# A four-layer graph network on one core: per-edge one-hots of the attention passes made on ScalarE, and the first pass's messages as four products

## The chip, the cores and the metric

The kernel runs on one core of one Trainium2 chip. The metric is the device time of one execution in microseconds; the time before is the median of three runs. TensorE (PE), VectorE (DVE), ScalarE (ACT), GpSimd (POOL) and SyncE (SP) run their own instruction streams and wait for each other through semaphores. Here POOL does little but issue gathers (indirect DMAs), and SP issues the plain DMAs.

## The reference, cut to what matters

Four graph layers run one after the other on 3125 nodes with 128 features and 53125 edges, which are sorted by destination: a one-head attention layer, a layer with eight relation matrices, two graph convolutions with a norm, and two four-head transformer convolutions. All of the message passing is "gather rows by source, weight them, sum them by destination". The attention layers weight by a softmax over the edges of a node:

```
e = jax.nn.leaky_relu(s_i[tgt] + s_j[src], negative_slope=NEG_SLOPE)
m = jax.ops.segment_max(e, tgt, num_segments=N)
ex = jnp.exp(e - m[tgt])
denom = jax.ops.segment_sum(ex, tgt, num_segments=N)
out = jax.ops.segment_sum(wx_src[src] * (ex / denom[tgt])[:, None], tgt, num_segments=N)
...
alpha = jnp.einsum('ehc,ehc->eh', q[dst], kj) / jnp.sqrt(jnp.asarray(C, x.dtype))
msg = (vj * w[..., None]).reshape(-1, H * C)
out = jax.ops.segment_sum(msg, dst, num_segments=n)
```

All data of the edges is float32.

## The kernel before, in words

The edges are cut into tiles of 128 (one edge for each partition), four tiles make a group (`TPG`), eight groups a chunk (`GPC`); there are 13 chunks and 104 groups. Six passes go over all groups: an attention pass with one head ("first pass", table `gat_rows`), three linear passes (`linear`, tables `relation_rows` and `gcn_rows`) and two attention passes with four heads ("key-value passes", table `key_value_rows`).

In each pass POOL issues four indirect DMAs for a group, one for each tile, into `gathered_rows`. In the attention passes this is a ring of 24 groups (first pass) or 15 (key-value passes): from then on POOL waits, ahead of each group, until DVE has made the messages of the group that held the slot (`msg_ready`).

An attention pass is a loop of steps, written out by hand on each engine. At step s:
- PE (`attention` of the tensor block) expands the queries of group s+1 to its edges with a one-hot matrix (`expand`, into `QX`), and then sums the messages of group s-12 to their nodes (`node_sums`): it clears a PSUM bank, multiplies the four tiles of `messages` by the one-hots by edge (`edge_node_onehot`, `Sb`, three groups deep) into `NU`, and the softmax factors by the same one-hots into `MTB`.
- ACT makes the other one-hots, which `expand` reads, four groups ahead (`targets`: Square, then Relu), copies a query term (`edge_terms`), and once per chunk, at the chunk's third step, takes the exponentials (`exponentials`).
- DVE adds `NU` and `MTB` of group s-13 to the sums in SBUF (`add_sums`), multiplies queries and keys of group s (`products`, L706, key-value passes alone; `head_sums`, L883, a step later), and makes the messages of group s-11 (`messages`) and, just behind them, that group's one-hots: both are tensor_tensor instructions of 128x512 with both inputs in SBUF.

Once per chunk a chain of short steps finds the segment maxima: DVE scores, a PE transpose, DVE scans (L931, L932), PE, DVE row scans, PE, DVE maxima (L951), PE, DVE `below_maxima`, ACT exponentials (L635), DVE `factors`. It is spread over the first three steps of the chunk, so that the messages of those steps stand behind its parts in DVE's program order.

A linear pass is simpler: DVE makes the one-hots by edge (the same tensor_tensor instruction, with no messages beside it) and adds sums; PE multiplies gathered rows by the one-hots.

DVE helpers record L706 for every tensor_tensor, and PE's `mm` records L1142, so rows are told apart by their tiles.

## Time and profile before

| | us |
|---|---|
| median of 3 runs | 4524.96 (4511.15 to 4550.44) |
| the profiled execution, its own time | 4557.78 |
| its span, first to last instruction | 4556.0 |
| POOL busy | 2642.1 (58%) |
| PE busy | 2200.5 (48%) |
| DVE busy | 1860.5 (41%) |
| ACT busy | 588.8 (13%) |

Busy time is the union of an engine's instructions; waiting, semaphores and the issue of plain DMAs do not count. A POOL gather row is the time in which GpSimd prepares an indirect DMA, not the time of the transfer. The profiled execution is 0.7% longer than the median of the runs. "Remote" in a waiting column means that the semaphore rose at a time for which the profile has no instruction's end beside it. Of the six passes, the first runs from about 130 to 880 us, the linear ones from 985 to 1580, 1640 to 2232 and 2272 to 2870, and the key-value ones from about 2953 to 3735 and from about 3800 to 4540; between them the node rows are normalised and multiplied by weights.

### The profile page before, as it was taken

The numbers are of one execution on the slowest core, as the hardware profiler recorded it, in microseconds if no ns is written. First come the engines' busy times: TensorE is split into PE (matmuls) and PEld (weight loads), VectorE is DVE, ScalarE is ACT, GpSimd is POOL, SyncE is SP. The second block draws the span as 40 slices with busy tenths as digits, with TensorE's granted clock in tenths as the row PEclk, the third lists the DMA queues.
The fourth block names the chain that finished last, engine by engine and source line by source line (L and its number), as shares of the span: only waits on it lengthen the run. The fifth ranks groups of instructions, "written<-read, shape, count | busy, mean of one in ns | idle before, by whom it ended". The sixth has DMA issues, their size and how long they took to land.

```text
span 4556.0 us, 43873 instructions
## 1 busy us (share of the span) xinstructions
PE 2200.5 (48%) x12256; PEld 1749.8 (38%) x12460; DVE 1860.5 (41%) x3953; ACT 588.8 (13%) x1289; POOL 2642.1 (58%) x2561
## 2 busy tenths in 40 slices
PE   2157766872333343223422233536655682666666
PEld 1145545632233332222322233225544462544445
DVE  4024544731222222212312222326665581666658
ACT  1122212130000010000100000212222211222220
POOL 0646666026666546667466666156666635766763
PEclk9987777875555665555655555658887795878777
DMA  3222322031111111111111111244544424544541
GB/s 71 66 52 62 67 60 64 15 133 45 47 47 46 40 45 44 47 46 48 42 47 47 45 48 45 64 128 137 142 137 135 134 63 130 145 140 135 144 133 45
DMA packets 345055, 356.71 MB, mean 78 GB/s; under 512 B 125614, under 2 KB 267637, under 8 KB 344821
## 3 DMA queue, kind: packets, MB, share of 16 engines
q0 software_dynamic: 93184, 219.12, 16.9%
q1 hardware_dynamic: 245494, 132.86, 11.0%
q10 hardware_dynamic: 6148, 1.93, 0.3%
q8 instruction: 114, 1.87, 0.2%
q14 instruction: 115, 0.94, 0.1%
HBM read 323.81 MB, written 30.05 MB: 78 GB/s over the span
## 4 chain that ended last, share of the span: by engine, by line
another core or an unknown queue 37%; PE 25%; DVE 17%; issue 12%; SPq 4%; ACT 2%; DMA 1%; POOL 1%; DVEq 1%; ACTq 0%; POOLq 0%
PE NU L1142 11%; PE QX L1142 8%; DVE sums_transposed L706 5%; PE MTB L1142 5%; SPq L397 3%; DVE extra_sums_transposed L706 2%; DVE messages L706 2%; DVE query_key_products L706 2%; DVE edge_node_onehot L706 1%; DVE scan_scores L883 1%; PE MID L1142 1%; POOL gathered_rows L469 1%; DVE gathered_rows L706 0%; DVEq L706 0%
## 5 line engine op out<-in xcount | busy, mean ns | idle before, releaser
L455 POOL DMA_INDIRECT gathered_rows<-key_value_rows,src_index x832 | 930.2, 1118 | 571.3 <-DVE messages L706 263.3
L469 POOL DMA_INDIRECT gathered_rows<-gcn_rows,src_index x832 | 804.5, 967 | 476.5 <-issue 242.3
L706 DVE TENSOR_TENSOR sums_transposed<-sums_transposed,NU 128x512 f32 x624 | 425.3, 682 | 1544.4 <-remote 1257.6
L1142 PE MATMUL NU<-start_penalty,zero_weights 128*128 128x512 bf16 x420 | 211.1, 503 | 951.7 <-DVE sums_transposed L706 787.4
L455 POOL DMA_INDIRECT gathered_rows<-gat_rows,src_index x416 | 445.6, 1071 | 363.3 <-issue 123.5
L1142 PE MATMUL NU<-gathered_rows 128*128 128x128 f32 x2496 | 485.3, 359 | 281.0 <-DVE sums_transposed L706 159.9
L1142 PEld LDWEIGHTS NU<-start_penalty,zero_weights 128*128 128x128 bf16 x624 | 77.6, 124 | 1243.0 <-DVE sums_transposed L706 975.1
L469 POOL DMA_INDIRECT gathered_rows<-relation_rows,src_relation_index x416 | 402.0, 966 | 211.5 <-issue 122.9
L1142 PEld LDWEIGHTS NU<-gathered_rows 128*128 128x128 f32 x2496 | 482.5, 272 | 53.5 <-issue 32.6
L1142 PEld LDWEIGHTS NU<-edge_node_onehot,messages 128*128 128x128 f32 x2496 | 387.7, 221 | 34.2 <-issue 16.1
L1142 PE MATMUL NU<-edge_node_onehot,messages 128*128 128x128 f32 x2496 | 387.0, 304 | 27.6 <-issue 20.4
L1142 PE MATMUL MTB<-edge_node_onehot,edge_factors 128*8 128x128 f32 (+1 forms) x2496 | 361.6, 293 | 0.0
L1142 PE MATMUL QX<-query_window,node_edge_onehot 128*128 128x132 f32 (+1 forms) x1248 | 202.9, 304 | 189.5 <-issue 111.0
L618 ACT ACTIVATE window_distance<-dst_in_window_row,minus_partition 128x512 bf16<-128x512 bf16 x312 | 225.2, 722 | 487.3 <-remote 283.1
L1142 PEld LDWEIGHTS MTB<-edge_node_onehot,edge_factors 128*8 128x8 f32 (+1 forms) x2496 | 238.2, 95 | 101.1 <-issue 16.6
L706 DVE TENSOR_TENSOR extra_sums_transposed<-extra_sums_transposed,MTB 8x512 f32 (+1 forms) x312 | 209.7, 672 | 127.2 <-remote 58.4
L1142 PEld LDWEIGHTS QX<-query_window,node_edge_onehot 128*128 128x128 f32 x1248 | 177.2, 218 | 218.9 <-issue 200.9
L1142 PE MATMUL QX<-query_window,relation_weights 128*128 128x132 f32 x832 | 164.5, 359 | 109.7 <-issue 87.1
L706 DVE TENSOR_TENSOR gathered_rows<-iota_window,dst_in_window_by_edge 128x512 f32<-128x512 f32 x312 | 212.9, 685 | 6.1 <-DMA relation_rows<-gathered_rows 6.1
L706 DVE TENSOR_TENSOR edge_node_onehot<-iota_window,dst_in_window_by_edge 128x512 f32<-128x512 f32 x312 | 210.3, 674 | 0.0
L706 DVE TENSOR_TENSOR messages<-gathered_rows,edge_factors 128x512 f32<-128x512 f32 x312 | 210.1, 673 | 0.0
L706 DVE TENSOR_TENSOR query_key_products<-QX,gathered_rows 128x512 f32<-128x512 f32 x208 | 140.2, 674 | 170.7 <-remote 109.8
(250 smaller groups left out, 2289.4 us busy)
## 6 DMA issues: line engine op xcount, KB each, us to landing
query_window<-query_rows SPq DMA_DIRECT2D x832, 66.0 KB
dst_in_window_row<-dst_in_window SPq DMA_DIRECT2D x156, 256.0 KB
gathered_rows<-gcn_rows,src_index POOLq DMA_INDIRECT x832
gathered_rows<-key_value_rows,src_index POOLq DMA_INDIRECT x832
relation_rows<-gathered_rows SPq DMA_DIRECT2D x25, 512.0 KB, 2.6
gathered_rows<-gat_rows,src_index POOLq DMA_INDIRECT x416
query_window<-gat_target_scores SPq DMA_DIRECT2D x416, 2.0 KB
gathered_rows<-relation_rows,src_relation_index POOLq DMA_INDIRECT x416
```

The costliest lines, as they stand in the source:

```text
L397: sp.dma_start(qwin[:, s % QS, t, 0:a["ww"]], a["win"][ds(bases[t], P), :]).then_inc(qwin_in[s % QS], 16)
L455: pool.indirect_dma_start(out=rows_of(a, s)[:, t, :], out_offset=None, in_=a["table"], in_offset=bass.IndirectOffsetOnAxis(ap=srcI[:, TPG ...
L469: pool.indirect_dma_start(out=lrows[:, TPG * (K % LRING) + t, :], out_offset=None, in_=p["table"], in_offset=bass.IndirectOffsetOnAxis(ap= ...
L618: own.step(act.activation(STa[:, s % 2, :], drow_sb[:, half, q:q + TPG * P], ACT.Square, bias=neg_iota_p[:]))
L706: return dve.tensor_tensor(o, x, y, op)
L883: d.step(dve.tensor_reduce(alphax[:, :, TPG * g:TPG * g + TPG].rearrange("p h t -> p t h"), prod[:, s % 2, :].rearrange("p (t h d) -> p t ...
L1142: return pe.matmul(o, l, r, start=start, stop=stop)
```

## The change

In the attention passes DVE no longer makes the one-hots by edge. ACT makes them, in a new function `edge_onehots`: four Square instructions of 128x128, (j - dst)^2 with the destination as a bias for each partition, and then one Relu of 128x512, relu(1 - x), in place. ACT does so at step s for group s-10, between `edge_terms(s)` and `targets(s+4)`; from the fourth group on it first waits until PE has finished with the buffer (`ex_ready`). PE now waits for `msg_ready` as well as `s_ready` ahead of `node_sums`. In the first pass the messages are four tensor_scalar instructions of 128x128, each with a factor for each partition, instead of one tensor_tensor of 128x512. The linear passes keep their one-hots on DVE.

```
--- before.py
+++ after.py
@@ -562,6 +562,14 @@
                 act.mul(bq[q][:, 3 * D:3 * D + 4], QXf[0][:, 520 + 4 * q:524 + 4 * q], SC)
             act.copy(facs[:], neg_iota_p[:].broadcast_to([P, 2])).then_inc(S["wprep_done"], 1)
 
+            def edge_onehots(to, s):
+
+                for t in range(TPG):
+                    last = act.activation(to[:, t, :], iota_j[:], ACT.Square, bias=dstP[:, TPG * s + t:TPG * s + t + 1], scale=-1.0)
+                own.step(last)
+                act.wait_ge(own.sem, own.value())
+                act.activation(to, to, ACT.Relu, bias=1.0, scale=-1.0).then_inc(S["s_ready"], 1)
+
             def deviations(m, j):
 
                 s, e = BATCH[j]
@@ -640,9 +648,14 @@
 
                 for s in range(TS):
                     targets(s)
-                for s in range(NG + 3):
+                for s in range(NG + LAG - 2):
                     if s < NG:
                         edge_terms(s)
+                    u = s + 2 - LAG
+                    if 0 <= u < NG:
+                        if u >= SBN:
+                            act.wait_ge(S["ex_ready"], b + u - SBN + 1)
+                        edge_onehots(Sb[:, u % SBN], u)
                     if s + TS < NG:
                         targets(s + TS)
                     c, r = divmod(s - GPC, GPC)
@@ -902,10 +915,13 @@
                     g = s % GPC
                     v = rows_of(a, s)[:, :, a["v0"]:a["v0"] + D].rearrange("p t (h d) -> p t h d", h=H)
                     f = pe8[:, s // GPC % 2, 0:H, TPG * g:TPG * g + TPG].rearrange("p h t -> p t h").unsqueeze(3).broadcast_to([P, TPG, H, D // H])
-                    tt(msg[:, s % 2].rearrange("p t (h d) -> p t h d", h=H), v, f, ALU.mult).then_inc(S["msg_ready"], 1)
-                    tt(Sb[:, s % SBN], iota_j[:].unsqueeze(1).broadcast_to([P, TPG, P]),
-                       dstP[:, TPG * s:TPG * s + TPG].unsqueeze(2).broadcast_to([P, TPG, P]),
-                       ALU.is_equal).then_inc(S["s_ready"], 1)
+                    if L3:
+                        last = tt(msg[:, s % 2].rearrange("p t (h d) -> p t h d", h=H), v, f, ALU.mult)
+                    else:
+                        for t in range(TPG):
+                            last = dve.tensor_scalar(msg[:, s % 2, t, :], v[:, t, 0, :],
+                                                     pe8[:, s // GPC % 2, 0, TPG * g + t:TPG * g + t + 1], None, ALU.mult)
+                    last.then_inc(S["msg_ready"], 1)
 
                 def self_scores(c):
                     return QXf[c % 2][:, 0:4 * TPC].rearrange("p (t w) -> p t w", w=4)
@@ -1293,6 +1309,7 @@
 
                     c, g = divmod(s, GPC)
                     off = offsets(s, f"off_{k}")
+                    pe.wait_ge(S["msg_ready"], b + s + 1)
                     pe.wait_ge(S["s_ready"], sb0 + s + 1)
                     clear(NU[s % 2], P)
                     for t in range(TPG):
```

Three places show how the instructions move. First ACT, in a key-value pass, at the third step of a chunk, where the exponentials stand (`edge_factors<-scores_below_max`); `window_distance` and the tile behind it are `targets`. Before:

```order
L629 COPY query_edge_term<-QX 128x4x4 [waits k_used,expand_done]
L618 ACTIVATE window_distance<-dst_in_window_row,minus_partition 128x512 [waits drow_in1]
L620 ACTIVATE relation_weights<-window_distance 128x512 [waits act_own]
L635 ACTIVATE edge_factors<-scores_below_max 128x128 [waits am_ready]
L637 ACTIVATE rescale_factors<-MID 128x1 [waits fac_psum]
L639 ACTIVATE rescale_factors<-MID 8x1
L629 COPY query_edge_term<-QX 128x4x4 [waits k_used,expand_done]
```

With the change:

```order
L637 COPY query_edge_term<-QX 128x4x4 [waits k_used,expand_done]
L568 ACTIVATE edge_node_onehot<-iota_window,dst_in_window_by_edge 128x128 [waits ex_ready]
L568 ACTIVATE edge_node_onehot<-iota_window,dst_in_window_by_edge 128x128 x3
L571 ACTIVATE edge_node_onehot<-edge_node_onehot 128x512 [waits act_own]
L626 ACTIVATE window_distance<-dst_in_window_row,minus_partition 128x512 [waits drow_in1]
L628 ACTIVATE relation_weights<-window_distance 128x512 [waits act_own]
L643 ACTIVATE edge_factors<-scores_below_max 128x128 [waits am_ready]
L645 ACTIVATE rescale_factors<-MID 128x1 [waits fac_psum]
L647 ACTIVATE rescale_factors<-MID 8x1
L637 COPY query_edge_term<-QX 128x4x4 [waits k_used,expand_done]
```

Four Squares and a Relu, with a wait for `ex_ready`, now stand between the copy of the query term and the targets, and so ahead of the exponentials.

Second DVE at the same place of the program: the messages of the third step, the factors of the chunk, and the next step up to its messages. Before:

```order
L706 TENSOR_TENSOR messages<-gathered_rows,edge_factors 128x512
L706 TENSOR_TENSOR edge_node_onehot<-iota_window,dst_in_window_by_edge 128x512
L706 TENSOR_TENSOR edge_factors<-edge_factors,edge_weight_by_edge 128x128 [waits p_ready]
L883 TENSOR_REDUCE scan_scores<-query_key_products 128x4x4 [waits k_used]
L706 ISA [waits nu_ready]
L706 TENSOR_TENSOR sums_transposed<-sums_transposed,NU 128x512
L706 REGISTER_ALU [waits ex_ready]
L706 TENSOR_TENSOR extra_sums_transposed<-extra_sums_transposed,MTB 8x512
L706 TENSOR_TENSOR query_key_products<-QX,gathered_rows 128x512 [waits gathered12,expand_done]
L706 TENSOR_TENSOR messages<-gathered_rows,edge_factors 128x512
```

With the change:

```order
L719 TENSOR_TENSOR messages<-gathered_rows,edge_factors 128x512
L719 TENSOR_TENSOR edge_factors<-edge_factors,edge_weight_by_edge 128x128 [waits p_ready]
L896 TENSOR_REDUCE scan_scores<-query_key_products 128x4x4 [waits k_used]
L719 ISA [waits nu_ready]
L719 TENSOR_TENSOR sums_transposed<-sums_transposed,NU 128x512
L719 REGISTER_ALU [waits ex_ready]
L719 TENSOR_TENSOR extra_sums_transposed<-extra_sums_transposed,MTB 8x512
L719 TENSOR_TENSOR query_key_products<-QX,gathered_rows 128x512 [waits gathered12,expand_done]
L719 TENSOR_TENSOR messages<-gathered_rows,edge_factors 128x512
```

The one-hots are gone from between the messages and the factors, which wait for the exponentials (`p_ready`).

Third DVE in the first pass, one step and the head of the next. Before:

```order
L706 TENSOR_TENSOR sums_transposed<-sums_transposed,NU 128x512
L706 REGISTER_ALU [waits ex_ready]
L706 TENSOR_TENSOR extra_sums_transposed<-extra_sums_transposed,MTB 3x512
L706 TENSOR_TENSOR messages<-gathered_rows,edge_factors 128x512
L706 TENSOR_TENSOR edge_node_onehot<-iota_window,dst_in_window_by_edge 128x512
L706 ISA [waits ex_used,nu_ready]
L706 TENSOR_TENSOR sums_transposed<-sums_transposed,NU 128x512
```

With the change:

```order
L719 TENSOR_TENSOR sums_transposed<-sums_transposed,NU 128x512
L719 REGISTER_ALU [waits ex_ready]
L719 TENSOR_TENSOR extra_sums_transposed<-extra_sums_transposed,MTB 3x512
L922 TENSOR_SCALAR messages<-gathered_rows,edge_factors 128x128 x4
L719 ISA [waits ex_used,nu_ready]
L719 TENSOR_TENSOR sums_transposed<-sums_transposed,NU 128x512
L719 REGISTER_ALU [waits ex_ready]
```

Two tensor_tensor instructions have become four tensor_scalar ones, with the signal to POOL and PE on the fourth.

## Rows read from the trace of the kernel before

**Rows 1.** The page, busy us (share of the span) xinstructions of each engine

```profile
PE 2200.5 (48%) x12256; PEld 1749.8 (38%) x12460; DVE 1860.5 (41%) x3953; ACT 588.8 (13%) x1289; POOL 2642.1 (58%) x2561
```

**Rows 2.** The page, the chain that ended last, share of the span by engine

```profile
another core or an unknown queue 37%; PE 25%; DVE 17%; issue 12%; SPq 4%; ACT 2%; DMA 1%; POOL 1%; DVEq 1%; ACTq 0%; POOLq 0%
```

**Rows 3.** Stretches (us): length, PE, PEld, DVE, ACT, POOL busy, clock, DMA, GB/s

```profile
235.00:818.00 583.00, 376.85 (x2233) 295.67 (x2274) 254.57 (x571) 122.13 (x209) 366.63 (x333) 0.76 0.27 60
818.00:880.00 62.00, 57.33 (x407) 44.05 (x413) 48.40 (x109) 12.78 (x23) 0.22 (x1) 0.93 0.09 17
1640.00:2232.00 592.00, 175.06 (x870) 154.39 (x886) 129.65 (x204) 0.00 (x0) 402.75 (x416) 0.58 0.16 46
3063.00:3675.00 612.00, 379.36 (x2468) 305.97 (x2515) 382.06 (x766) 131.01 (x302) 409.39 (x356) 0.80 0.48 135
```

**Rows 4.** Groups of lines: POOL gathers, xcount | busy, mean ns | idle before

```profile
L455 POOL DMA_INDIRECT gathered_rows<-key_value_rows,src_index x832 | 930.2, 1118 | 571.3 <-DVE messages L706 263.3 <-issue 248.0 <-DMA query_rows<-gathered_rows 60.0
L469 POOL DMA_INDIRECT gathered_rows<-gcn_rows,src_index x832 | 804.5, 967 | 476.5 <-issue 242.3 <-remote 127.4 <-DMA gcn_rows<-gathered_rows 106.5
...
L455 POOL DMA_INDIRECT gathered_rows<-gat_rows,src_index x416 | 445.6, 1071 | 363.3 <-issue 123.5 <-DMA gat_target_scores<-gathered_rows 122.0 <-DVE messages L706 117.9
```

**Rows 5.** The waits of POOL: us in total, times, longest

```profile
POOL gathered_rows L455 <- DVE messages L706: 381.2, 62, 35.8
```

**Rows 6.** Time order, key-value pass: start, us, engine, what [idle before]

```profile
3262.50 0.95 POOL L455 DMA_INDIRECT gathered_rows<-key_value_rows,src_index  x1 [0.30 <-issue]
...
3282.76 0.67 DVE L706 TENSOR_TENSOR messages<-gathered_rows,edge_factors 128x512 f32<-128x512 f32 x1
3282.83 2.03 POOL L455 DMA_INDIRECT gathered_rows<-key_value_rows,src_index  x1 [0.30 <-issue]
...
3283.36 0.67 DVE L706 TENSOR_TENSOR edge_node_onehot<-iota_window,dst_in_window_by_edge 128x512 f32<-128x512 f32 x1
```

**Rows 7.** The same in a linear pass

```profile
1820.97 0.94 POOL L469 DMA_INDIRECT gathered_rows<-gcn_rows,src_index  x1 [0.30 <-issue]
1821.30 0.68 DVE L706 TENSOR_TENSOR gathered_rows<-iota_window,dst_in_window_by_edge 128x512 f32<-128x512 f32 x1
```

**Rows 8.** The same, key-value pass, where POOL waits for messages

```profile
3316.70 0.42 DVE L931 TENSOR_TENSOR_SCAN forward_max<-start_penalty,MID 128x128 f32<-128x128 bf16 x1 [9.17 <-remote]
...
3321.20 0.67 DVE L706 TENSOR_TENSOR messages<-gathered_rows,edge_factors 128x512 f32<-128x512 f32 x1
...
3322.14 1.16 POOL L455 DMA_INDIRECT gathered_rows<-key_value_rows,src_index  x1 [8.14 <-DVE messages L706]
...
3328.38 0.67 DVE L706 TENSOR_TENSOR messages<-gathered_rows,edge_factors 128x512 f32<-128x512 f32 x1
...
3329.32 1.36 POOL L455 DMA_INDIRECT gathered_rows<-key_value_rows,src_index  x1 [2.26 <-DVE messages L706]
```

**Rows 9.** Groups of DVE lines: xcount | busy, mean ns

```profile
L706 DVE TENSOR_TENSOR edge_node_onehot<-iota_window,dst_in_window_by_edge 128x512 f32<-128x512 f32 x312 | 210.3, 674 | 0.0
L706 DVE TENSOR_TENSOR messages<-gathered_rows,edge_factors 128x512 f32<-128x512 f32 x312 | 210.1, 673 | 0.0
...
L762 DVE TENSOR_SCALAR relation_weights<-query_key_products,relation_coefficients 128x128 f32<-128x128 f32 x8 | 1.5, 263 | 0.0
```

**Rows 10.** Groups of ACT lines: xcount | busy, mean ns | idle before

```profile
L618 ACT ACTIVATE window_distance<-dst_in_window_row,minus_partition 128x512 bf16<-128x512 bf16 x312 | 225.2, 722 | 487.3 <-remote 283.1 <-PE QX L1142 99.2 <-issue 81.4
...
L620 ACT ACTIVATE node_edge_onehot<-window_distance 128x512 f32<-128x512 bf16 x156 | 98.2, 630 | 5.0
...
L576 ACT ACTIVATE normed_block<-x_rows,minus_mean_scaled,inverse_deviation 128x128 f32<-128x128 f32 x100 | 48.9, 492 | 14.4 <-DVE minus_mean_scaled L789 13.8 <-PE MTB L1180 0.2
...
L594 ACT ACTIVATE gathered_rows<-QX,inverse_root_degree 128x128 f32<-128x128 f32 x38 | 13.7, 361 | 9.4 <-PE QX L1142 9.4
```

**Rows 11.** Time order, the exponentials and the factors of a chunk

```profile
3273.13 0.29 ACT L635 ACTIVATE edge_factors<-scores_below_max 128x128 f32<-128x128 f32 x1
...
3273.60 0.27 DVE L706 TENSOR_TENSOR edge_factors<-edge_factors,edge_weight_by_edge 128x128 f32<-128x128 f32 x1
```

## The prediction

> **What bounds the kernel now.** I read the page first. No engine is near full: POOL 58%, PE 48%, DVE 41%, ACT 13% [rows 1]. The chain of waits puts 37% on semaphores whose releaser the trace does not show and 25% on PE [rows 2]; that is a list of who was late, not yet of what would help. So I took stretches. Inside an attention pass POOL is busy 367 of 583 and 409 of 612 us; in a linear pass, with half the PE and DVE work, 403 of 592 [rows 3]. Passes with very different arithmetic take nearly the same time, and what they share is 416 gathers each. The time order shows why: an undisturbed gather takes 0.95 us and the next begins 0.30 us after it [rows 6], so a group of four costs 4 x 1.25 = 5.0 us and 104 groups 520 us, most of a pass. Only the end of a pass, after the last gather, is PE's (57.3 of 62 us) [rows 3].
>
> The groups of lines then show what the attention passes have of their own. The same gather takes 967 ns in the linear passes, 1071 in the first pass, 1118 in the key-value passes [rows 4]. One gather of 2.03 us lies beside the messages and, back to back, the one-hots on DVE, two instructions with both inputs in SBUF [rows 6]; one beside a single one-hot in a linear pass takes 0.94 [rows 7]. Walking over all gathers I find the excess where such DVE instructions follow each other, and next to none beside one alone. The reader is to see that DVE is not short of time but takes time from POOL.
>
> POOL also waits for messages: 381.2 us, 62 times [rows 5]; 24 of these are in the first pass, and of 38 in the key-value passes half are about 8 us and half under 3. One of each kind is shown [rows 8]. The long one begins with a PE result that DVE sees 9.17 us late (no instruction's end beside it), in the chunk's chain of maxima. The one-hots stand behind the messages, so they are not in that wait, but in the interval to the next messages.
>
> **The change, part by part.** One-hots on DVE: 312 x 674 ns = 210.3 us go [rows 9]; beside them nothing waits directly, so their worth is what they cost others.
>
> A. Key-value gathers. Without the second instruction of the pair a gather should be near the linear 967, which also has one such DVE instruction for each group. The bounds are no gain (0) and 832 x (1118 - 967) = 125.6 us [rows 4]. I take 985: an eighth of the excess is left for the chunk's scans and maxima, which still follow each other on DVE; 832 x 0.133 = **-110.7 us**. I choose near the upper end because it is nearest to the case in rows 7.
>
> The Trainium skill, page "SBUF — State Buffer", section "Who interferes with whom", says that a tensor_tensor with two SBUF inputs holds only the read side of the port that DVE shares with GpSimd, and infers that descriptors, which are written, are not held up by it. By that rule A and B would be nothing and the sum some 11 us of cost. The 2.03 us in rows 6 speaks against it here.
>
> B. First-pass gathers. The pair is replaced by four products, of which each reads one tensor and a factor for each partition. Bounds: 0 and 416 x (1071 - 967) = 43.3 us [rows 4]. The trace has no such run of four beside gathers, so I take the middle, 1019: 416 x 0.052 = **-21.6 us**.
>
> C. ACT. Each step gains four Squares, between 0.36 and 0.49 us each, and one Relu of 0.63 [rows 10]: 2.07 to 2.6 us. With the targets' 0.72 + 0.63 a step is 3.4 to 4.0 us of ACT, below POOL's 5.0, so ACT does not become the pace. Behind the new work (and behind its wait for PE) stand the targets, which are four steps ahead of their use and have that as cover, and once per chunk the exponentials. Those now end at 3273.42, and DVE takes the factors at 3273.60 [rows 11], straight behind the one-hots. With 2.1 us more on ACT and DVE there 0.6 earlier, DVE stands some 2.4 us; with the messages' 0.67 ahead of that and the factors, the scores, two sums and the products (about 2.6) behind, the next messages come 5.7 us after the last, where POOL needs 5.0. Each of 26 key-value chunks then loses 0.7: **+18 us**. Bounds: 0 (DVE's next step waits for late PE sums anyway) and 26 x 2.4 = 62. PE's added wait for messages costs nothing: the one-hots it waited for stood behind them. The one-hots issue no DMAs, and are moved past nothing on POOL or SP.
>
> D. The waits under 3 us in the key-value passes: the interval between two messages loses a one-hot, 19 x 0.6 = **-11 us**; bounds 0 and 11, since a wait can shift to the next late PE result.
>
> E. Four products: the tensor_scalar of 128x128 has eight rows in 1.5 us, so four take about 0.84 us (an estimate from their starts), against 0.67 [rows 9]: 24 waits of the first pass x 0.17 = **+4 us**. Bounds: 4 x 0.263 - 0.67 = 0.38 each, 9 us, and 0.
>
> At the ends of the passes PE is the bound, so nothing is won there.
>
> Sum: -110.7 - 21.6 + 18 - 11 + 4 = -121 us, so 4557.8 becomes 4436.5. The profiled execution is 0.7% above the median, and at that ratio (0.9928) the median 4525 becomes **4404**. One percent (45 us) is about what a measurement of this kernel tells from no change.
>
> **The rivals.**
> 1. Forecast, chance 0.55: 4345 to 4450. Low: A and B at their upper ends, D, and nothing for C and E, 4557.8 - 180 = 4378, or 4346, taken as 4345. High: C at 62, 4480, or 4448, taken as 4450.
> 2. The freed POOL time turns into waiting, 0.22. POOL only reaches the end of its ring earlier and stands longer for messages that a late PE result holds [rows 8]. For it: 37% of the chain is such lateness [rows 2]. Against it: in the trace these late signals come 2.6 to 2.9 us after POOL stops, in the waits I followed, so an earlier stop should bring them earlier. With a quarter of A and B kept, 33 + 11 - 18 - 4 = 22 us, about 4503 (4450 to 4530).
> 3. The four products hold POOL up as much as the pair did, 0.08: B is nothing, the rest stands: 4458, or 4426. For it: they occupy DVE for 0.84 us without a break. Against it: none of them has a second tensor.
> The Trainium skill, the same section, says that a tensor_scalar in DVE's two-port mode shuts GpSimd out of the shared port for the whole instruction. By that, rival 3 holds; no row here shows it.
> 4. Slower, 0.13: the exponentials behind ACT's one-hots decide every chunk. ACT is in order, and a late PE signal that frees the one-hots' buffer then also holds the exponentials, then DVE's factors, then all that stands behind them. It decides if the stretch from the exponentials to the next messages is what POOL waits for, that is, if the gathers' excess was inside waits anyway (A and B nothing). Price: 39 chunks x 2.4 = 94, less D: 4641, or about 4608. Against it: after these factors DVE has spare time before POOL needs the next slot in most chunks.
> The Trainium skill, page "ScalarE: Activation LUTs", section "Rules for kernel authors", says to put relu and the like on VectorE, where they run up to about three times faster. By rows 9 and 10 that is 0.67 against 2.07 to 2.6 us, which is this rival if ACT's time is on the path.
> 5. Gathers stay as they are because the excess has another cause, 0.02: about 4525 to 4536.
>
> **How the numbers follow.** The likeliest is 4404. The range 4345 to 4520 holds rivals 1 and 3 and most of 2 and leaves out 4, 5 and the ends, about 2 in 10. Faster by over 1% (below 4480): 0.55 + 0.08 + about a quarter of rival 2 = 0.68. Within 1%: the rest of 2 and rival 5, 0.18. Slower: 0.14, rival 4 and a little for what I have not seen.
>
> **What would show it.** A: the mean of the key-value gather falls from 1118 to 970 to 1000, and the passes shorten by about 55 us each, with the idle time behind messages near 263 us in those passes, as before [rows 4]. Rival 2: the gather falls and the waits grow by as much. B or rival 3: the first pass's gather at 1019, or still at 1071 or over. C or 4: a row of factors with 2 to 3 us of idle time ahead, released by the exponentials, and messages more than 5 us apart behind it. ACT's busy time should be near 588.8 + 312 x 2.1 to 2.6. What would make it wrong above all is a gather whose length does not follow DVE's pairs.

## The result and the profile after

The changed kernel takes 4640.16 us (median of 10 runs, 4625.58 to 4662.03); the kernel before, on the same chip, 4528.86 us (10 runs, 4511.15 to 4550.44). The ratio is 1.0242 (95% interval 1.0216 to 1.0269): slower by 2.4%, where a gain of 2.7% was forecast. The profiled execution has a span of 4618.0 us against 4556.0, 62 us more.

The engines' busy times, from the profile's page of the changed kernel (columns as in [rows 1]):

```profile
PE 2314.3 (50%) x12256; PEld 1826.8 (40%) x12460; DVE 1697.7 (37%) x3953; ACT 1145.8 (25%) x2849; POOL 2472.2 (54%) x2561
```

POOL lost 169.9 us of work against [rows 1] and DVE 162.8; PE, its weight loads and ACT grew. Still the kernel is longer. The gathers, by groups of lines (as [rows 4]):

```profile
L455 POOL DMA_INDIRECT gathered_rows<-key_value_rows,src_index x832 | 806.1, 969 | 716.3 <-DVE messages L719 411.7 <-issue 245.2 <-DMA query_rows<-gathered_rows 59.4
L469 POOL DMA_INDIRECT gathered_rows<-gcn_rows,src_index x832 | 804.2, 967 | 476.6 <-issue 246.8 <-remote 129.2 <-DMA gcn_rows<-gathered_rows 100.2
...
L455 POOL DMA_INDIRECT gathered_rows<-gat_rows,src_index x416 | 396.3, 953 | 442.7 <-DVE messages L922 206.9 <-DMA gat_target_scores<-gathered_rows 121.0 <-issue 114.9
```

Every gather is now as short as in the linear passes: 1118 has become 969, 1071 has become 953 [rows 4]. The wait for messages beside it went the other way: 263.3 to 411.7 us and 117.9 to 206.9. The waits of POOL alone (as [rows 5]):

```profile
POOL gathered_rows L455 <- DVE messages L719: 411.7, 88, 36.7
...
POOL gathered_rows L455 <- DVE messages L922: 206.9, 45, 30.9
```

133 waits of 618.6 us stand against 62 of 381.2 [rows 5], 237 us more: about the 173 us that the attention passes' gathers saved (930.2 + 445.6 against 806.1 + 396.3) plus the 62 us of the loss.

How one such wait comes about, in time order in a key-value pass of the changed kernel, first DVE:

```profile
3264.34 0.67 DVE L719 TENSOR_TENSOR messages<-gathered_rows,edge_factors 128x512 f32<-128x512 f32 x1
...
3274.28 0.69 DVE L719 TENSOR_TENSOR sums_transposed<-sums_transposed,NU 128x512 f32 x1 [8.43 <-remote]
...
3276.08 0.67 DVE L719 TENSOR_TENSOR messages<-gathered_rows,edge_factors 128x512 f32<-128x512 f32 x1
```

then PE and POOL in the same stretch:

```profile
3263.27 1.05 PE L1158 MATMUL NU<-edge_node_onehot,messages 128*128 128x128 f32 x8
...
3271.20 2.10 PE L1158 MATMUL QX<-query_window,relation_weights 128*128 128x132 f32 x8 [5.69 <-issue]
...
3277.24 1.03 PE L1158 MATMUL QX<-query_window,relation_weights 128*128 128x132 f32 x7 [0.38 <-issue]
```

```profile
3271.33 0.95 POOL L455 DMA_INDIRECT gathered_rows<-key_value_rows,src_index  x1 [0.30 <-issue]
3277.02 0.95 POOL L455 DMA_INDIRECT gathered_rows<-key_value_rows,src_index  x1 [4.75 <-DVE messages L719]
```

PE's node sums end at about 3264.3 by their record, but DVE gets to add them only at 3274.28. POOL meanwhile has issued eight gathers without a break and reached the end of its ring at 3272.28. DVE's next messages at 3276.08 let it go on at 3277.02. Faster gathers would have saved nothing in this stretch unless the signal had come sooner: POOL would only have stood still for longer.

The signal comes soon after POOL stops, and that is the rule. Of the key-value passes' waits for messages over 3 us, 48 of 60 in the changed kernel hold a late signal that DVE gets 1.3 to 2.8 us after POOL's last gather; in the kernel before it is 19 of 24, after 1.9 to 3.2 us.

The stretches answer to two lines of [rows 3]:

```profile
235.00:818.00 583.00, 414.71 (x2115) 315.94 (x2154) 209.37 (x688) 254.68 (x587) 300.90 (x317) 0.71 0.26 57
3063.00:3675.00 612.00, 401.75 (x2351) 321.40 (x2393) 316.86 (x655) 288.25 (x740) 331.79 (x337) 0.80 0.48 133
```

In the first pass PE does less in the same time (2115 matmul records against 2233) and is busier for it (414.71 us against 376.85), with the granted clock at 0.71 against 0.76.

### The profile page after: what moved, and what is told of

It reads as the page before. It is cut to its first block, busy times and chain, and to the rows that moved or that the text cites. A ratio compares the mean times of both kernels' runs of the same rounds, so it can differ in the third digit from the quotient of the medians.

```text
span 4618.0 us, 45789 instructions
## 1 busy us (share of the span) xinstructions
PE 2314.3 (50%) x12256; PEld 1826.8 (40%) x12460; DVE 1697.7 (37%) x3953; ACT 1145.8 (25%) x2849; POOL 2472.2 (54%) x2561
## 4 chain that ended last, share of the span: by engine, by line
another core or an unknown queue 37%; PE 26%; issue 15%; DVE 13%; SPq 3%; ACT 2%; DMA 1%; POOL 1%; DVEq 1%; ACTq 0%; POOLq 0%
PE NU L1158 11%; PE QX L1158 8%; PE MTB L1158 6%; DVE sums_transposed L719 4%; SPq L397 2%; DVE extra_sums_transposed L719 2%; DVE query_key_products L719 1%; DVE messages L719 1%; PE MID L1158 1%; DVE scan_scores L896 1%; POOL gathered_rows L469 1%; DVE messages L922 1%; ACT edge_node_onehot L568 0%; DVE gathered_rows L719 0%
## 5 line engine op out<-in xcount | busy, mean ns | idle before, releaser
L455 POOL DMA_INDIRECT gathered_rows<-key_value_rows,src_index x832 | 806.1, 969 | 716.3 <-DVE messages L719 411.7
L455 POOL DMA_INDIRECT gathered_rows<-gat_rows,src_index x416 | 396.3, 953 | 442.7 <-DVE messages L922 206.9
L568 ACT ACTIVATE edge_node_onehot<-iota_window,dst_in_window_by_edge 128x128 f32<-128x128 f32 x1248 | 398.0, 391 | 296.7 <-remote 218.5
L1158 PEld LDWEIGHTS NU<-edge_node_onehot,messages 128*128 128x128 f32 x2496 | 420.7, 238 | 37.7 <-issue 15.9
L1158 PE MATMUL NU<-edge_node_onehot,messages 128*128 128x128 f32 x2496 | 419.1, 322 | 29.8 <-issue 23.0
L1158 PE MATMUL MTB<-edge_node_onehot,edge_factors 128*8 128x128 f32 (+1 forms) x2496 | 400.2, 314 | 0.0
L1158 PE MATMUL QX<-query_window,node_edge_onehot 128*128 128x132 f32 (+1 forms) x1248 | 224.2, 324 | 252.8 <-issue 165.4
L1158 PEld LDWEIGHTS QX<-query_window,node_edge_onehot 128*128 128x128 f32 x1248 | 197.1, 239 | 285.5 <-issue 267.8
L637 ACT COPY query_edge_term<-QX 128x16 f32<-128x16 f32 x208 | 38.3, 184 | 827.5 <-DVE query_key_products L719 686.1
L1158 PEld LDWEIGHTS QX<-query_window,relation_weights 128*128 128x128 f32 x832 | 147.8, 264 | 208.5 <-issue 208.5
```

The source lines that it names most:

```text
L455: pool.indirect_dma_start(out=rows_of(a, s)[:, t, :], out_offset=None, in_=a["table"], in_offset=bass.IndirectOffsetOnAxis(ap=srcI[:, TPG ...
L568: last = act.activation(to[:, t, :], iota_j[:], ACT.Square, bias=dstP[:, TPG * s + t:TPG * s + t + 1], scale=-1.0)
L637: act.copy(qwe[:, s // GPC % 2, :, TPG * g:TPG * (g + 1)].rearrange("p h t -> p t h"), QX[s % 2][:, :, D:D + HEADS]).then_inc(S["qwe_kept" ...
L1158: return pe.matmul(o, l, r, start=start, stop=stop)
```

## The experiments

Three theories were set against each other first. **Late signals**: the gathers are not the pace; a loop is, in which PE's signals come late while gathers stream, DVE waits for PE, POOL for DVE's messages. **ScalarE's queue**: the one-hots on ACT hold the targets and exponentials. **Four products**: the first pass's messages became slower. A fourth came up on the way, that slow gathers were of use (**breaks**). The measured ratios, each against the kernel before run beside it, with the gathers' means and POOL's waits for messages from the profile. The runs were made on several chips, on which the kernel before took 4499 to 4548 us, so the ratios are what to compare:

| run | ratio (95% interval) | gather ns, key-value / first | waits for messages, us |
|---|---|---|---|
| before | 1 | 1118 / 1071 | 381 |
| the change | 1.0242 (1.0216 to 1.0269) | 969 / 953 | 619 |
| e1 old messages | 1.0168 (1.0129 to 1.0207) | 969 / 985 | 609 |
| e2 products alone | 1.0005 (0.9981 to 1.0029) | 1115 / 1019 | 416 |
| e3 one-hots last on ACT | 1.0116 (1.0075 to 1.0158) | 986 / 954 | 601 |
| e4 spare one-hots on DVE | 1.0091 (1.0066 to 1.0116) | 1070 / 1027 | 456 |
| e5 one-hots apart on DVE | 1.0070 (1.0047 to 1.0093) | 1026 / 1017 | 513 |
| e6 change, 3 memsets a group | 0.9560 (0.9508 to 0.9612) | 994 / 960 | 25 |
| e7 before, 3 memsets a group | 0.9586 (0.9535 to 0.9636) | 1020 / 1114 | 2 |
| e9 before, a quarter of the gathers once the ring is full | 0.8641 (0.8595 to 0.8686) | 1117 / 1047 | 895 |
| e11 change, 1 memset | 1.0187 (1.0129 to 1.0244) | 976 / 956 | 543 |
| e12 change, 2 memsets | 1.0006 (0.9985 to 1.0028) | 978 / 962 | 351 |
| e14 change, 6 every other group | 0.9761 (0.9720 to 0.9802) | 991 / 959 | 90 |
| e16 before, 2 memsets | 0.9692 (0.9652 to 0.9732) | 1091 / 1116 | 91 |
| e17 change, 1 after each gather | 0.9592 (0.9553 to 0.9630) | 1015 / 965 | 64 |
| e18 e3 and 3 memsets | 0.9475 (0.9441 to 0.9509) | 975 / 961 | 1 |
| e19 e5 and 3 memsets | 0.9590 (0.9556 to 0.9624) | 1006 / 1051 | 2 |

**e1, the first pass's old messages in the changed kernel.**

```
-                    if L3:
-                        last = tt(msg[:, s % 2].rearrange("p t (h d) -> p t h d", h=H), v, f, ALU.mult)
-                    else:
...
-                    last.then_inc(S["msg_ready"], 1)
+                    tt(msg[:, s % 2].rearrange("p t (h d) -> p t h d", h=H), v, f, ALU.mult).then_inc(S["msg_ready"], 1)
```

> One-hots by edge on ScalarE as in the change, but the first pass's messages stay one tensor_tensor of 128x512. Three theories. Late signals: the gathers stream without breaks, PE's signals come late, POOL reaches the end of its ring sooner and waits; then the first pass's gathers are fast here too (mean 955 to 985 ns) and nothing comes back: 4620 to 4650 us. ScalarE's queue: the new one-hots hold the targets and the exponentials; the same time, 4620 to 4650. Four products: the first pass's loss of about 31 us comes from them and goes: 4600 to 4615.

Measured 4627.4 us, ratio 1.0168: 0.7% of the 2.4% comes back, some 34 us. As a gain that is near what the four-products theory said (31 us); as a time it lies in the range of the other two. The intervals almost touch, so it decides little.

**e2, the four products alone**: the same lines put into the kernel before.

> The kernel before with the four products in the first pass alone; the one-hots stay on VectorE. Late signals: the first pass's gathers become somewhat faster (1000 to 1040 ns against 1071), which is worth nothing there: 4525 to 4545 us. ScalarE's queue: nothing to queue, 4525 to 4533. Four products: the loss of the first pass is theirs, 4555 to 4565.

Measured 4553.75 us, ratio 1.0005: the products and the faster gathers that come with them change nothing together. The gather of the first pass fell to 1019 ns, and POOL's waits there rose from 117.9 to 156.6 us. If the products cost anything here, the shorter gathers (21.8 us of POOL's time) made up for it; the run can't tell the two apart.

**e3, ACT's one-hots at the end of the step.**

```
                     if s < NG:
                         edge_terms(s)
-                    u = s + 2 - LAG
-                    if 0 <= u < NG:
...
-                        edge_onehots(Sb[:, u % SBN], u)
                     if s + TS < NG:
                         targets(s + TS)
...
                         exponentials(c)
+                    u = s + 2 - LAG
+                    if 0 <= u < NG:
...
+                        edge_onehots(Sb[:, u % SBN], u)
```

> The changed kernel with ScalarE's one-hots moved to the end of each step, behind the targets and the exponentials. Late signals: the order on ScalarE hardly matters, 4625 to 4650 us. ScalarE's queue: the exponentials and targets are no longer held; the 94 us of the prediction's slower case come back and the faster gathers show, 4400 to 4560.

Measured 4601.83 us, ratio 1.0116: half of the loss comes back, none of the forecast gain, and the time lies between the two theories' ranges. DVE's waits for the factors' exponentials tell of it. In the kernel before, and then in the changed kernel:

```profile
DVE edge_factors L706 <- ACT edge_factors L635: 3.4, 2, 2.4
```

```profile
DVE edge_factors L719 <- issue: 31.0, 14, 2.2
DVE edge_factors L719 <- ACT edge_factors L643: 26.3, 11, 4.2
```

and in e3:

```profile
DVE edge_factors L719 <- ACT edge_factors L643: 9.7, 18, 2.4
...
DVE edge_factors L719 <- issue: 2.3, 6, 0.4
```

57.3 us became 12.0, and the time fell by 1.26% of 4540, 57 us (35 to 79 by the two intervals).

**e5, one-hots on DVE, but not behind the messages** (between the two additions, for the group that comes next; PE waits for the messages too).

```
                     tt(numS[:, w], numS[:, w], NU[s % 2][:], ALU.add).then_inc(S["nu_used"], 1)
+                    if s + 2 < NG:
+                        edge_onehots(s + 2)
                     dve.wait_ge(S["ex_ready"], b + s + 1)
...
```

> The kernel before with the same one-hot instruction on VectorE, but not back to back with the messages: it stands between the two additions to the sums, one step ahead. ScalarE is as before. The gathers should be fast (970 to 1000 ns in the key-value passes). Late signals: fast gathers are worth nothing or less, 4520 to 4640 us, with longer waits of POOL for messages. ScalarE's queue: with ScalarE out of it the gain of the prediction's terms A and B shows, 4390 to 4450.

Measured 4581.15 us, ratio 1.0070. The gathers of both kinds gained 99.5 us of POOL's time, though not as much as expected (1026 ns); the waits grew by 132 us. ACT had no part in it. Shorter gathers did not make the kernel faster but a little slower. The move also puts 0.67 us of DVE's work ahead of the second addition, which PE waits for; what of the 0.7% comes from that isn't told apart.

**e4, the changed kernel and a one-hot on DVE that nobody reads.**

```
                     last.then_inc(S["msg_ready"], 1)
...
+                    d.step(tt(hrow[:].rearrange("p a d -> p (a d)").bitcast(bf16).rearrange("p (t w) -> p t w", w=P),
+                              iota_j[:].unsqueeze(1).broadcast_to([P, TPG, P]),
+                              dstP[:, TPG * s:TPG * s + TPG].unsqueeze(2).broadcast_to([P, TPG, P]), ALU.is_equal))
...
```

> The changed kernel, and VectorE again makes a one-hot of 128x512 right behind the messages, into a buffer that nobody reads: VectorE and the gathers are loaded as before the change (key-value gathers near 1118 ns), with ScalarE's one-hots still there. POOL has time to spare (the pace is the loop of late PE signals, messages and ring slots): 4630 to 4665 us, with POOL's waits for messages shorter by what the gathers grow. Breaks (slow gathers are pauses in the stream, and they let PE's signals through): 4560 to 4610. Gathers set the pace, as the prediction had it: 110 to 170 us more, 4750 or over.

Measured 4582.09 us, ratio 1.0091: 312 more instructions on DVE, and the kernel is 1.5% faster than without them. By this run alone it could be DVE's own delay that helps, and not the slower gathers; e6 slows POOL directly.

**e6 and e7, three memsets on POOL behind each group of gathers.**

```
                         ).then_inc(gathered[s % slots], 16)
+                    if s < NG - 1:
+                        for _ in range(3):
+                            pool.wait_ge(own.sem, own.value())
+                            own.step(pool.memset(hrow[:], 0.0))
...
```

> The changed kernel with three memsets on POOL after each group of gathers in the attention passes, about 1.0 to 1.3 us a group, some 310 to 400 us of POOL in all. POOL has time to spare: 4630 to 4680 us. Breaks let the signals through: 4500 to 4610, with fewer or shorter late signals. Gathers set the pace: 4950 or over.

> The kernel before with the same pauses on POOL. POOL has time to spare: 4530 to 4600 us (its waits for messages, 381 us, take most of the pauses up). Breaks: 4450 to 4530. Gathers set the pace: 4840 to 4930.

Measured 4340.78 and 4356.77 us, ratios 0.9560 and 0.9586, both below every range above. About 300 us of work for nothing, on the engine that the prediction called the pace, and the changed kernel is 6.7% faster than without it, the kernel before 4.1%. POOL's waits for messages are all but gone (25 and 2 us). What became of the late signals, by DVE's waits in a key-value pass of e7 (3010 to 3549 us):

```profile
DVE query_key_products L712 <- DMA gathered_rows<-key_value_rows,src_index: 101.3, 43, 5.4
...
DVE forward_max L937 <- remote: 1.5, 1, 1.5
DVE extra_sums_transposed L712 <- remote: 1.4, 2, 0.8
```

In e7 they are all but gone, and DVE waits for gathers instead. In e6 they are fewer and shorter but not gone (29.8 us in 14 waits for the sums of a key-value pass).

The first chunk of the first pass shows the most. While POOL fills the ring, nothing stops it. DVE waits for PE's expanded queries there; the columns are the total, the times and the longest, first in the kernel before, then in e9 (below), which leaves the filling of the ring as it was, and last in e7:

```profile
DVE query_edge_term L706 <- remote: 135.5, 1, 135.5
```

```profile
DVE query_edge_term L707 <- remote: 135.2, 1, 135.2
```

```profile
DVE query_edge_term L712 <- DMA gathered_rows<-gat_rows,src_index: 250.9, 13, 48.7
```

With memsets between the groups the wait of 135 us is one of 48.7, and a gather ends it. POOL pays for such starts when it first reaches the end of its ring: three of its 62 waits, one in each attention pass, are 30.7, 35.8 and 33.4 us long. The change leaves them (30.9, 36.7 and 35.5), the memsets remove them, so some 100 us of the waits that are gone in e6 and e7 stood at the starts of the passes and not in the steps behind.

**e9, a quarter of the gathers** in the kernel before: from the second use of a ring slot on it leaves out three of four, so it computes on old rows.

```
...
-                    for t in range(TPG):
+                    for t in range(TPG if s < slots else 1):
```

> The kernel before with three of four gathers left out from the second use of each ring slot on (the attention passes then work on old rows in three of four tiles). PE's signals late because of the stream: the late signals nearly go, and a step costs what VectorE and PE need, some 3.3 us: each attention pass falls by 200 to 300 us, 3650 to 3950. If the signals are late whatever POOL does, or the chain of maxima sets the pace: 4350 to 4500.

Measured 3927.5 us, ratio 0.8641. The longest waits of DVE in a key-value pass, first in the kernel before (3063 to 3675 us), then in e9 (2860 to 3260 us); the columns are the total, the times and the longest:

```profile
DVE forward_max L931 <- remote: 80.1, 9, 12.7
DVE segment_max L951 <- remote: 61.2, 5, 16.4
DVE extra_sums_transposed L706 <- remote: 19.9, 12, 3.7
...
DVE sums_transposed L706 <- remote: 13.4, 9, 2.1
```

```profile
DVE sums_transposed L707 <- PE NU L1143: 19.0, 12, 3.1
DVE extra_sums_transposed L707 <- PE MTB L1143: 9.3, 20, 1.3
DVE forward_max L932 <- PE MID L1271: 3.3, 6, 0.6
```

With the stream thinned, DVE waits for a PE result only until its recorded end, and the late signals ("remote") are not among the waits. So the gather stream makes PE's signals late; that is shown. The same stretch of the changed kernel (3090 to 3708 us):

```profile
DVE sums_transposed L719 <- remote: 134.3, 18, 9.9
...
DVE extra_sums_transposed L719 <- remote: 25.7, 8, 5.1
DVE forward_max L947 <- remote: 22.2, 3, 10.2
DVE segment_max L967 <- remote: 20.1, 3, 6.8
```

The longest late signals did not grow with the change (16.4 us before, 10.2 after). They moved: the once-a-chunk chain of maxima waits for them 6 times instead of 14, the sums of the steps 18 times instead of 9, for 134.3 us instead of 13.4. In all, DVE waits 203.5 us for them in this stretch, and 175.0 before.

**e11, e12, e16: fewer memsets.** As e6, with one or two, and two in the kernel before.

> The changed kernel with one memset on POOL after each group in place of three: a break of about 0.3 us. With three (1.07 us, 4341 us) POOL hardly waits any more, so each pass is then POOL's own stream, 104 x 5.9 us. Any break suffices: the stream is 104 x 5.3 = 550 us a pass and the kernel 4145 to 4230 us. The break has to be about as long as the signals need (1 us): the waits for messages come back, 4500 to 4640. The breaks do nothing and a slower stream alone helped: 4450 to 4600.

> The changed kernel with two memsets after each group, a break of about 0.65 us, 104 x 5.6 = 585 us of stream a pass. Any break suffices: 4235 to 4280 us. About 1 us is needed: some waits come back, 4350 to 4500.

> The kernel before with two memsets after each group (three gave 4357 us). Its gathers also stop for VectorE's pairs, so it has more breaks than the changed kernel. Any break suffices: 4300 to 4360 us, since its first pass did not come down to the stream with three. About 1 us is needed: 4380 to 4500.

Measured 4613.57, 4537.2 and 4390.31 us; e12 is slower than either of its ranges. With 0, 1, 2 and 3 memsets the changed kernel stands at 1.0242, 1.0187, 1.0006 and 0.9560. The kernel before, whose gathers stop for DVE's pairs, is at 0.9692 with two: it needs fewer.

**e14 and e17: the delay in other pieces**, six memsets after every second group, which is e6's delay, or one after each gather, which is a third more of it (408 us of memsets against 297).

> The changed kernel with the same three memsets a group on average, but six after every second group: a break of about 2 us after eight gathers. If only the mean rate of the stream counts: 4330 to 4355 us, as with three after each group. If each break lets out what has piled up and must come often: 4380 to 4560. If a long break is what lets the signals out: waits stay at nothing, 4330 to 4355, with fewer late signals over 2 us than the 102 to 127 of a pass there.

> The changed kernel with one memset on POOL after each gather, four a group: about as much break in all as the three behind each group (4341 us), but in pieces of some 0.2 us. If what counts is how much slower the stream is: 4290 to 4400 us. If one break has to be long enough (about 1 us): the waits for messages stay and come on top, 4550 to 4700.

Measured 4423.01 us (0.9761) and 4318.11 us (0.9592). Four memsets a group, one after each gather, do as well as three in a row after four gathers; lumped over two groups the same delay does less. So it isn't one long break that is needed. A slower, evenly spread stream is enough. My account of breaks of 1 us fell with this.

**e18 and e19: memsets with e3 and with e5.**

> The changed kernel with ScalarE's one-hots at the end of each step and three memsets after each group. Without breaks that order was worth about 38 us. If its worth is in the loop that the breaks shorten, POOL's stream hides it now: 4330 to 4350 us, as with the one-hots ahead. If ScalarE's order costs something of its own at the ends of the passes too: 4305 to 4325.

> One-hots on VectorE, apart from the messages, and three memsets after each group. If with breaks every version runs at POOL's stream, where the one-hots are made does not matter: 4325 to 4365 us. If VectorE's stops in the gathers were a part of the breaks in the kernel before: 4380 or over.

Measured 4260.16 us (0.9475) and 4314.38 us (0.9590). Both times lie below their ranges, on the chip where the kernel before is fastest (4499.24 us). e18 beats both kernels: 5.2% under the kernel before. Where its time is set, by DVE's longest waits over the whole run and POOL's groups of lines:

```profile
DVE query_key_products L725 <- DMA gathered_rows<-key_value_rows,src_index: 355.1, 140, 6.2
DVE query_edge_term L725 <- DMA gathered_rows<-gat_rows,src_index: 103.4, 8, 48.4
```

```profile
L455 POOL DMA_INDIRECT gathered_rows<-key_value_rows,src_index x832 | 811.1, 975 | 284.0 <-issue 228.3 <-DMA query_rows<-gathered_rows 54.9 <-POOL normed_block L462 0.8
...
L455 POOL DMA_INDIRECT gathered_rows<-gat_rows,src_index x416 | 399.8, 961 | 234.0 <-DMA gat_target_scores<-gathered_rows 122.6 <-issue 109.9 <-DVE messages L928 1.1
L462 POOL MEMSET normed_block<- 128x256 f32 x927 | 296.8, 320 | 35.6
```

Here DVE waits 355 us for gathers in the key-value passes and 103 in the first, and POOL no longer waits for messages: the gather stream is now the pace. The first of these rows in the kernel before was

```profile
DVE query_key_products L706 <- DMA gathered_rows<-key_value_rows,src_index: 2.4, 1, 2.4
```

one wait in all of its steps. And now the prediction's prices hold for the passes. Against e7, whose DVE pairs are still there, with these rows,

```profile
L455 POOL DMA_INDIRECT gathered_rows<-key_value_rows,src_index x832 | 848.2, 1020 | 288.9 <-issue 222.2 <-DMA query_rows<-gathered_rows 65.6 <-POOL normed_block L462 0.8
...
L455 POOL DMA_INDIRECT gathered_rows<-gat_rows,src_index x416 | 463.3, 1114 | 235.8 <-DMA gat_target_scores<-gathered_rows 124.4 <-issue 109.4 <-DVE messages L712 1.6
```

the first pass's gathers are 63.5 us shorter in e18, and that pass, from its first gather to its last, went from 684 to 624 us; the key-value gathers are 37.1 us shorter, and the two passes together went from 1291 to 1254. The two runs are from different chips; by the ratios e18 is 1.1% faster than e7, some 50 us and not 97. On e7's own chip e6 has the same gain in its first pass, 623 us from first to last gather, but gives 37 us of it back behind the last gather (159 us until the next pass begins, against 122 in e7 and 121 in e18), and its ratio is no better than e7's by more than the intervals.

## Why the prediction was wrong, point by point

**What bounds the kernel: wrong, and the rest fell with it.** The step that failed is "what they share is 416 gathers each", from which I took POOL's stream for the pace. The trace spoke against that: POOL waited 381 us for messages [rows 5], while DVE, in the steps of the attention passes, is seen to wait for a gather once, for 2.4 us. An engine that sets the pace is waited for. The runs show a loop in its place: the stream makes PE's signals late, DVE waits for PE, POOL for DVE. e9 and e7 show its first link, and e2 and e5 that faster gathers become waits without any help of ACT (38.7 and 132 us more of them).

**A and B: right in size, worth nothing.** The gathers came out at 969 and 953 ns where 985 and 1019 were taken; the attention passes' gathers fell by 173 us, more than the 132 of the sum. All of it became waits, and e18 against e7 shows what such a saving is worth to a pass when the stream is the pace. The four products don't hold gathers up at all (953 ns is under the linear 967), so rival 3 was wrong too. One reading was too strong: a gather beside a single one-hot is not undisturbed in the trace of the kernel before, 1158 ns on average where no other instruction of DVE overlaps it in the `gcn_rows` passes (45 gathers), against 946 with none at all. The Trainium skill, page "SBUF — State Buffer", section "Who interferes with whom", infers that a tensor_tensor with two SBUF inputs doesn't hold up descriptor generation; the measurement differs, since the key-value gather fell from 1118 to 969 ns when the second instruction of the pair went. Which part of a gather is held up no run shows.

**C: mis-sized.** Taken at 18 us with a bound of 62; DVE stands 57.3 us for the factors where it stood 3.4, and e3 gives 57 us of the kernel back. The single wait was right, 25 waits of 2.3 us where 2.4 were forecast; wrong, by e3, was that only 0.7 of each would reach the time. The Trainium skill, page "ScalarE: Activation LUTs", section "Rules for kernel authors", would have relu on VectorE; its factor of three is for bf16, and this data is float32. Without memsets the runs lean that way (e5 at 1.0070; one-hots on ACT at 1.0116 in e3, whose interval overlaps e5's, and 1.0242 in the change), with them they don't (e19 at 0.9590, e18 at 0.9475): with DVE's one-hots the gathers take 1006 and 1051 ns, with ACT's 975 and 961. e18 has the four products too, so the pair differs in more than the place of the one-hots. Each one-hot took ACT 398.0 + 196.5 us over 312 of them, 1.9 us, a little under the 2.07 to 2.6 of the forecast:

```profile
L568 ACT ACTIVATE edge_node_onehot<-iota_window,dst_in_window_by_edge 128x128 f32<-128x128 f32 x1248 | 398.0, 391 | 296.7 <-remote 218.5 <-PE MTB L1158 58.2 <-issue 16.8
...
L571 ACT ACTIVATE edge_node_onehot<-edge_node_onehot 128x512 f32<-128x512 f32 x312 | 196.5, 630 | 9.9
```

**D and E.** The prediction counted 24 waits in the first pass and 38 in the others; the trace has 20 and 42, and of the 42, 18 are under 3 us, 22 between 3 and 12, and two over 33. The small waits of the key-value passes did not shorten: under 3 us there are 28 after the change instead of 18, and between 3 and 6 us 48 instead of 7. Four products take 92.5 us over 104 groups,

```profile
L922 DVE TENSOR_SCALAR messages<-gathered_rows,edge_factors 128x128 f32<-128x128 f32 x416 | 92.5, 281 | 0.0
```

or 0.89 us where 0.84 were estimated. What they cost the kernel is nothing that e2 shows, and some 0.7% in the changed kernel (e1); 4 us were taken.

**The rivals.** Rival 2 had the mechanism, freed POOL time that turns into waits for late PE results, and got its size wrong: I let a quarter of the gain stay, since an earlier stop of POOL should bring the signals earlier. It does, and the waits are shorter (4.7 us on average against 6.1), but there are 133 of them instead of 62: if a signal comes out only when POOL stops, each has to be paid for with a stop. Rival 4, slower by way of the exponentials, has the right side and about half of the loss (1.26 of 2.42%). The other half may be the faster stream (0.70% in e5, which has gathers less fast than the change) and the products (0.74% in e1). These shares come from separate runs and sum to 2.70, within what their intervals allow; that they add up is not shown. PE's clock does not account for the loss: over the whole profiled execution the granted clock is 0.706 before, 0.703 with the change and 0.704 in e17, whose ratio is 6% lower.

**Still open** is how a stream of gathers delays a PE signal. PE is not alone in it. While POOL fills the ring of the first pass in the kernel before, SP's register steps at the query windows' line took 0.70 us each (186 to 220 us, median), and 0.03 to 0.04 in e7 (151 to 163 us), so that the plain DMAs, which PE waits for, are issued late too. Which of the two comes first no run shows. The bytes moved don't decide it: the linear passes move 46 GB/s and the key-value passes 135 [rows 3], and both have such late signals (their "remote" waits in [rows 4] and [rows 8]). Why a delay after every group helps more than the same delay lumped after every second one is open too.

## What to carry to other kernels

Before an engine is called the pace, look for who waits for it: if its consumer never does and it waits for the consumer, making it faster only moves its wait. Where a loop closes over a ring of buffers, slow the suspected engine on purpose once; a kernel that gets faster by it tells more than any sum of busy times. Price a saving only after that.

## What was not expected of the hardware

Some 300 us of idle memsets on POOL, about 1 us a group, made the kernel before 4.1% faster and the changed kernel 6.7%. A stream of gathers 1.25 us apart delays PE's signals by up to some 10 us in the stretch shown above, and by more while the ring fills, where ACT's waits for PE's expanded queries are 20 to 21 us each (first pass, 155 to 243 us); with a quarter of the gathers the delays leave the list of waits. In the stretch of the first pass above the granted clock, a mixture of its two levels of 1.2 and 2.4 GHz, fell from 0.76 to 0.71. A stretch of a key-value pass shows it close up: until 3265.6 us the granted clock is 1.00, then PE has nothing to do for 5.69 us, and the eight matmuls behind that took 2.10 us at 0.50, the lower level; from 3277.24 on seven of the same kind took 1.03, at 1.00 again.
